# GpSimd's passes at other times, and two of six embedding chunks as fp32r products of high and low parts

### What is the reference?

```python
h = einsum("bnf,fh->bnh", patches, W)            # 512 image tokens, 768 features each
h = concatenate([h, txt], axis=1)                # 1536 tokens in all
# attention on layernorm(h): q, k, v = sigmoid(4 * (batchnorm(x @ W.T) - 1))
qk = heads(q * k) * 16 ** -0.5
vv = einsum("bhnd,bhne->bhde", v, v)
h = h + einsum("bhnd,bhde->bhne", qk, vv) @ Wp.T + bp
# feed-forward on layernorm(h), 1024 hidden features, ternary weights
Wq = sign(W) * minimum(round(abs(W) / gamma), 1) # gamma = mean(abs(W)) + 1e-6
h = h + layernorm(gelu(x @ Wq_fc.T)) @ Wq_proj.T
```

### Which lines change?

The second and the fourth chunk of the embedding are rounded to a high part by ScalarE, VectorE subtracts it for a low part, and TensorE takes the three products high x high, high x low and low x high instead of one in fp32; the order of its products around the transposes changes with it. The warm-up products read a column of -0.5 instead of the ones. GpSimd's additions of the bias and of the row, its powers and its scales stand in another order. On VectorE several small operations and the query-key product have the form with two operations (scalar_tensor_tensor) instead of tensor_scalar or tensor_tensor; two small constants that were computed once are folded into them, and their two operations are gone. One subtraction, att_lo(0, 0), now stands before qkv_affine_end(Q, 1).

```diff
...
+SPLIT_CHUNKS = (1, 3)
...
@@ -192,6 +195,8 @@

         embed, _, _ = place("embed", [P, PATCH_CHUNKS, GROUP + DIM], fp32, at_x2T)
         act_qkv, at_qkv, _ = place("act_qkv", [P, 3 * DIM_CHUNKS, TOKENS])
+        embed_hi, _, after = place("embed_hi", [P, len(SPLIT_CHUNKS), GROUP + DIM], fp32r, at_qkv)
+        embed_lo, _, _ = place("embed_lo", [P, len(SPLIT_CHUNKS), GROUP + DIM], fp32r, after)
...
@@ -612,17 +618,35 @@
                     .then_inc(bank_full[BANK[what]], 1)
...
+            pe.wait_ge(pool_constants, 1)
+            warm = minus_half[:, 0:1].broadcast_to([P, P])
+            for _ in range(WARM_UP_PRODUCTS):
+                pe.matmul(psum[:, 7, 0:P], warm, warm, start=True, stop=True)
             pe.wait_ge(pool_constants, 2)
-            for _ in range(WARM_UP_PRODUCTS):
-                pe.matmul(psum[:, 7, 0:P], ones[:, :], ones[:, :], start=True, stop=True)


             def embed_chunk(f):
                 pe.wait_ge(embed_loaded[f], 16)
                 for t in range(IMAGE_TILES):
-                    last = pe.matmul(psum[:, BANK[("embed", t)], 0:DIM], embed[:, f, P * t:P * (t + 1)],
-                                     embed[:, f, GROUP:GROUP + DIM], start=(f == 0), stop=(f == PATCH_CHUNKS - 1))
-                    if f == PATCH_CHUNKS - 1:
+                    pe.matmul(psum[:, BANK[("embed", t)], 0:DIM], embed[:, f, P * t:P * (t + 1)],
+                                     embed[:, f, GROUP:GROUP + DIM], start=(f == 0), stop=False)
+
+            def embed_highs(j):
+
+                pe.wait_ge(embed_hi_ready, j + 1)
+                for t in range(IMAGE_TILES):
+                    pe.matmul(psum[:, BANK[("embed", t)], 0:DIM], embed_hi[:, j, P * t:P * (t + 1)],
+                              embed_hi[:, j, GROUP:GROUP + DIM], start=False, stop=False)
+
+            def embed_lows(j):
+
+                pe.wait_ge(embed_lo_ready, j + 1)
+                done = j == len(SPLIT_CHUNKS) - 1
+                for t in range(IMAGE_TILES):
+                    dst, at = psum[:, BANK[("embed", t)], 0:DIM], slice(P * t, P * (t + 1))
+                    pe.matmul(dst, embed_hi[:, j, at], embed_lo[:, j, GROUP:GROUP + DIM], start=False, stop=False)
+                    last = pe.matmul(dst, embed_lo[:, j, at], embed_hi[:, j, GROUP:GROUP + DIM], start=False, stop=done)
+                    if done:
                         last.then_inc(bank_full[BANK[("embed", t)]], 1)

             def xnT_group(group):
@@ -630,11 +654,16 @@
                     transpose_xn(k, group)

             first, second, image = order
-            for f in range(5):
-                embed_chunk(f)
+            embed_chunk(0)
+            embed_highs(0)
+            embed_chunk(2)
+            embed_lows(0)
+            embed_highs(1)
+            embed_chunk(4)
+            embed_chunk(5)
             pe.wait_ge(identity_loaded, 16)
             xnT_group(first)
-            embed_chunk(5)
+            embed_lows(1)
             qkv_lows_last(V, 0, first, 0)
             xnT_group(second)
             qkv(V, 1, first)
@@ -809,6 +838,9 @@
...

+            for j, f in enumerate(SPLIT_CHUNKS):
+                act.wait_ge(embed_loaded[f], 16)
+                act.activation(embed_hi[:, j, :], embed[:, f, :], ACT.Copy).then_inc(embed_hi_ready, 1)
             act.wait_ge(text_loaded[0], 16)
...
+            pool.memset(norm_eps[:, :], NORM_EPS).then_inc(eps_ready, 1)
...
@@ -978,11 +1011,9 @@
             pool.wait_ge(proj_bias_loaded, 16)
             for n in range(GROUPS):
                 pool.wait_ge(xn_ready[n], GROUP_TILES)
-            add_bias(range(0, 4))
             bn_rsqrt(qkv_index(K, 0))
-            pool.wait_ge(bn_ready, qkv_index(K, 0) + 1)
-            add_bias(range(4, 7))
             bn_rsqrt(qkv_index(K, 1))
+            pool.wait_ge(bn_ready, qkv_index(K, 1) + 1)
             pool.wait_ge(threshold_ready, 1)
             pool.wait_ge(sign_ready, 2)
             pool.tensor_scalar(down_abs[:, 0:HIDDEN], down_abs[:, 0:HIDDEN], thresholds[:, 1:2], None, ALU.is_gt)\
@@ -992,22 +1023,26 @@
             pool.tensor_tensor(down_sign[:, 0:HIDDEN], down_sign[:, 0:HIDDEN].bitcast(fp32), down_abs[:, 0:HIDDEN], ALU.mult)\
                 .then_inc(down_pool_ready, 1)
             for c in range(DIM_CHUNKS):
+                if c:
+                    add_bias(range(0, 3))
                 bn_rsqrt(qkv_index(Q, c))
                 for group in (second, image) if c == 0 else (image,):
                     pool.wait_ge(sigmoid_ready, GROUPS * qkv_index(Q, c) + order.index(group) + 1)
                     q = act_qkv[:, qkv_index(Q, c), cols(group)]
                     pool.tensor_tensor(q, q, act_qkv[:, qkv_index(K, c), cols(group)], ALU.mult)\
                         .then_inc(qk_pool_ready, 1)
-            add_bias(range(7, TILES))
-            for pair in range(PAIRS):
+            add_bias(range(3, 8))
+            second_norm_scale(0)
+            add_bias(range(8, TILES))
+            for pair in range(1, PAIRS):
                 second_norm_scale(pair)
             shift_h2(0)
+            g_rsqrt(0)
             shift_h2(1)
-            g_rsqrt(0)
             subtract_mean(0)
-            shift_h2(2)
             g_rsqrt(1)
             subtract_mean(1)
+            shift_h2(2)
             g_rsqrt(2)


@@ -1029,8 +1064,8 @@
                     dve.bn_aggr(norm_moments[:, layer, t, :], norm_stats[:, layer, t, :]).then_inc(norm_moment, 1)
                 dve.wait_ge(norm_moment, done + len(tiles))
                 ts = slice(tiles[0], tiles[-1] + 1)
-                dve.tensor_scalar(norm_var[:, layer, ts], norm_moments[:, layer, ts, 1], NORM_EPS, None, ALU.add)\
-                    .then_inc(norm_var_ready, 1)
+                dve.scalar_tensor_tensor(norm_var[:, layer, ts], norm_moments[:, layer, ts, 1], 1.0,
+                                         norm_eps[:, 0:len(tiles)], ALU.mult, ALU.add).then_inc(norm_var_ready, 1)

             def normalise(n, group):
                 dve.wait_ge(norm_rstd_ready, n + 1)
@@ -1071,8 +1106,8 @@
                 dve.wait_ge(bn_stat, len(qkv_stats))
                 dve.bn_aggr(bn_moments[:, j, :], bn_stats[:, j, :]).then_inc(bn_moment, 1)
                 dve.wait_ge(bn_moment, j + 1)
-                dve.tensor_scalar(bn_var[:, j:j + 1], bn_moments[:, j, 1:2], NORM_EPS, None, ALU.add)\
-                    .then_inc(bn_var_ready, 1)
+                dve.scalar_tensor_tensor(bn_var[:, j:j + 1], bn_moments[:, j, 1:2], 1.0, norm_eps[:, 0:1],
+                                         ALU.mult, ALU.add).then_inc(bn_var_ready, 1)

             def ternary_up(k):
                 part = slice(HIDDEN * k, HIDDEN * (k + 1))
@@ -1090,10 +1125,10 @@
             def qkv_affine_end(m, c):
                 j = qkv_index(m, c)
                 dve.wait_ge(bn_rstd_ready, j + 1)
-                dve.tensor_tensor(bn_slope[:, j:j + 1], bn_rstd[:, j:j + 1], bn_gain[:, j:j + 1], ALU.mult)\
-                    .then_inc(bn_slopes, 1)
-                dve.tensor_tensor(bn_minus_slope[:, j:j + 1], bn_rstd[:, j:j + 1], bn_minus_gain[:, j:j + 1], ALU.mult)\
-                    .then_inc(bn_slopes, 1)
+                dve.scalar_tensor_tensor(bn_slope[:, j:j + 1], bn_rstd[:, j:j + 1], SIGMOID_SLOPE, gain4[:, j:j + 1],
+                                         ALU.mult, ALU.mult).then_inc(bn_slopes, 1)
+                dve.scalar_tensor_tensor(bn_minus_slope[:, j:j + 1], bn_rstd[:, j:j + 1], -SIGMOID_SLOPE,
+                                         gain4[:, j:j + 1], ALU.mult, ALU.mult).then_inc(bn_slopes, 1)
                 dve.wait_ge(bn_slopes, 2 * (j + 1))
                 dve.scalar_tensor_tensor(bn_shift[:, j:j + 1], bn_moments[:, j, 0:1], bn_minus_slope[:, j:j + 1],
                                          bn_offset[:, j:j + 1], ALU.mult, ALU.add).then_inc(bn_ready, 1)
@@ -1135,7 +1170,8 @@
                 if i == GROUP_TILES - 1:
                     ts = slice(GROUP_TILES * order[s], GROUP_TILES * (order[s] + 1))
                     dve.wait_ge(g_moment, GROUP_TILES * (s + 1))
-                    dve.tensor_scalar(g_var[:, ts], g_moments[:, ts, 1], NORM_EPS, None, ALU.add).then_inc(g_var_ready, 1)
+                    dve.scalar_tensor_tensor(g_var[:, ts], g_moments[:, ts, 1], 1.0, norm_eps[:, :], ALU.mult, ALU.add)\
+                        .then_inc(g_var_ready, 1)

             def g_lo(s, i):
                 for c in (2 * i, 2 * i + 1):
@@ -1166,9 +1202,17 @@

             first, second, image = order
             dve.wait_ge(text_loaded[0], 16)
+            def embed_low_parts(j):
+                dve.wait_ge(embed_hi_ready, j + 1)
+                dve.tensor_tensor(embed_lo[:, j, :], embed[:, SPLIT_CHUNKS[j], :], embed_hi[:, j, :].bitcast(fp32),
+                                  ALU.subtract).then_inc(embed_lo_ready, 1)
+
+            dve.wait_ge(eps_ready, 1)
+            embed_low_parts(0)
             norm_statistics(0, 0, tiles_of(first))
```

(16 more changed lines are left out.)

### What did one profiled run look like?

The page is one execution under the profiler, slowest core; times in us unless marked ns, Lnnn a source line. Parts: engine busy times, 40 slices in busy tenths (PEclk is TensorE's granted clock), DMA queues, the critical chain, the costliest instruction groups (busy, mean ns, idle before and its releaser), DMA issues.

```text
span 127.5 us, 2538 instructions
## 1 busy us (share of the span) xinstructions
PE 121.9 (96%) x966; PEld 106.6 (84%) x966; DVE 101.7 (80%) x240; ACT 71.4 (56%) x107; POOL 62.9 (49%) x82
## 2 busy tenths in 40 slices
PE   6999999999998999999999999789999999999991
PEld 6888888887886897789987688668899899999990
DVE  0047789998989799769899999998899959995621
ACT  4003869996998460898156588867763556530000
POOL 1005211019495836176239999989957980200000
PEclk9999999999999999999999999999999999999999
DMA  4999992030000300000000000000001110112212
GB/s 132 313 395 397 418 405 78 0 84 1 0 0 3 82 5 5 0 0 5 0 0 0 0 8 3 0 0 0 5 0 41 41 41 5 41 41 82 79 49 82
DMA packets 4620, 9.06 MB, mean 71 GB/s; under 512 B 640, under 2 KB 2688, under 8 KB 4352
## 3 DMA queue, kind: packets, MB, share of 16 engines
q1 hardware_dynamic: 4608, 8.90, 19.8%
HBM read 6.80 MB, written 1.57 MB: 66 GB/s over the span
## 4 chain that ended last, share of the span: by engine, by line
PE 40%; DVE 38%; POOL 7%; DMA 6%; issue 4%; ACT 2%; SPq 2%; DVEq 0%; POOLq 0%; ACTq 0%
PE psum L437 18%; PE psum L443 7%; DMA h<-text_in 6%; DVE bn_stats L1064 5%; DVE g_stats L1130 4%; PE psum L586 4%; PE psum L595 4%; DVE norm_stats L1024 3%; POOL bn_rstd L925 3%; DVE xnT_lo L1049 3%; DVE xn L1038 2%; PE psum L570 2%; DVE x2T_low L1057 2%; PE psum L565 2%; DVE up_sign L1080 2%
## 5 line engine op out<-in xcount | busy, mean ns | idle before, releaser
L437 PE MATMUL psum<-down_sign,gT_hi 128*128 128x256 f32 x96 | 23.6, 286 | 0.0
L437 PE MATMUL psum<-down_sign,gT_lo 128*128 128x256 f32 x96 | 23.3, 283 | 0.0
L806 ACT ACTIVATE gT_hi<-psum,columns 128x512 fp32r<-128x512 f32 x24 | 15.2, 687 | 8.4 <-PE psum L443 8.4
L437 PEld LDWEIGHTS psum<-down_sign,gT_lo 128*128 128x128 f32 x96 | 18.4, 191 | 0.1
L437 PEld LDWEIGHTS psum<-down_sign,gT_hi 128*128 128x128 f32 x96 | 18.3, 191 | 0.1
L1144 DVE SCALAR_TENSOR_TENSOR gT_lo<-psum,columns,gT_hi 128x512 fp32r<-128x512 f32 x24 | 16.8, 742 | 1.6 <-ACT gT_hi L806 1.5
L800 ACT ACTIVATE g<-psum,norm_rstd 128x1024 f32<-128x1024 f32 x12 | 13.4, 1116 | 6.7 <-PE psum L595 6.3
L1130 DVE BATCH_NORM_STATS2 g_stats<-g 128x6 f32<-128x512 f32 x24 | 15.2, 673 | 0.0
L772 ACT ACTIVATE act_qkv<-psum,bn_shift,bn_slope 128x512 f32<-128x512 f32 x18 | 12.7, 779 | 4.4 <-DVE bn_shift L1098 4.4
L1024 DVE BATCH_NORM_STATS2 norm_stats<-h 128x6 f32<-128x256 f32 x20 | 7.3, 413 | 8.6 <-DMA h<-text_in 8.6
L586 PE MATMUL psum<-up_sign,x2T_hi 128*128 128x512 f32 x48 | 13.9, 410 | 0.0
(11 more groups left out here) (113 smaller groups left out, 252.8 us busy)
## 6 DMA issues: line engine op xcount, KB each, us to landing
embed<-embed_in SPq DMA_DIRECT2D x6, 384.0 KB, 5.8
out<-h SPq DMA_DIRECT2D x12, 128.0 KB, 1.7
h<-text_in SPq DMA_DIRECT2D x2, 512.0 KB, 6.7
w_up<-w_up_in SPq DMA_DIRECT2D x1, 1024.0 KB, 9.6
w_down<-w_down_in SPq DMA_DIRECT2D x1, 1024.0 KB, 11.6
w_qkv<-w_qkv_in SPq DMA_DIRECT2D x1, 512.0 KB, 8.4
w_qkv<-w_qkv_in SPq DMA_DIRECT2D x1, 256.0 KB, 7.9
w_proj<-w_proj_in SPq DMA_DIRECT2D x1, 256.0 KB, 11.7
```

The costliest lines, as they stand in the source:

```text
L437: last = pe.matmul(dst, stationary, moving, start=(i == 0), stop=(i == len(pairs) - 1))
L806: act.activation(gT_hi[s % 2][:, c, :], full(("gT", c, order[s])), ACT.Copy, scale=ln_w[:, c:c + 1])\
```

### How long did it take before?

| | before |
|---|---|
| time, median of 3 runs | 129.39 us (129.02 to 130.12) |
| profiled execution, its own time | 129.33 us |
| profiled execution, its span | 127.5 us |
| PE busy | 121.9 us (96%) |
| PEld busy | 106.6 us (84%) |
| DVE busy | 101.7 us (80%) |
| ACT busy | 71.4 us (56%) |
| POOL busy | 62.9 us (49%) |

### What did the forecast say?

TensorE, busy 96% of the span, was taken to bound the kernel where the change acts. +0.8 (late embedding) - 1.4 (epsilon addition) - 0.4 (smaller delays) = -1.0 us gave 128.4 us, range 127.3 to 129.7 us.

### Did it help?

The edit hardly moved the run time (+0.42%).

| | before | after |
|---|---|---|
| time, median of 21 runs each | 129.58 us (129.02 to 130.37) | 130.33 us (129.74 to 131.85) |
| profiled execution, its own time | 129.33 us | 129.74 us |
| profiled execution, its span | 127.5 us | 128.0 us |
| PE busy | 121.9 us (96%) | 121.2 us (95%) |
| PEld busy | 106.6 us (84%) | 106.6 us (83%) |

The ratio is 1.0042, with an interval from 1.0025 to 1.0059: the change makes the kernel slower by about 0.54 us (0.0042 x 129.58). The ratio leaves out the two slowest runs after, 131.71 and 131.85 us at a slightly lower granted clock, while the medians in the table, over all runs, are 0.75 us apart. TensorE has 0.7 us less to do and the kernel is slower all the same, so the question is where TensorE idles. The two profiled spans differ by 0.5 us, close to the measured difference, and can be compared stage by stage.

The account below looks back on a forecast made before the run.

Parts of the forecast that it names:

- a late embedding: Start of the kernel: TensorE waits for the fifth chunk's load, at about 11.4 us, so QKV begins 0.8 us later.
- the addition of epsilon at L1138: VectorE operation beside GpSimd's passes: 1.66 us falls to about 0.2, giving back 1.3 to 1.5 us of time.
- smaller delays of that kind: Other small delays like that of the epsilon addition: some 0.4 us given back, most of it only where TensorE waits.
- GpSimd's new order only gives back: GpSimd in another order, with the other instruction form, was counted only among the returns: -1.4 and -0.4 us.
- VectorE's subtractions fall into its idle time: Embedding split at the start: VectorE's subtractions, about 1 us each, were to fall into its idle time.
- the returns: Time given back by the epsilon addition and smaller delays: -1.4 and -0.4 us in the sum.
- The other side that I had named: Time returned on VectorE doesn't reach TensorE, only the late embedding stays: 130.2 us; no chance of its own given.

### Why was the prediction wrong?

I had said 128.4 us, from +0.8 for a late embedding, -1.4 for the wait that the addition of epsilon at L1138 of the kernel before had caused, and -0.4 for smaller delays of that kind. Measured were 130.33 us against 129.58, by the ratio 0.5 us slower, where I had said 1.0 us faster.

**The main cause.** The step that failed is the claim that GpSimd's new order only gives back. That order holds one line whose cost I had put at nothing and that costs about 1.1 to 1.3%: GpSimd waits for the batch norm of K's second half before its two passes over the down weights. The changed kernel without that line took 128.59 us, ratio 0.9912 against 1.0042 with it (about 1.7 us), and the kernel before with that line alone took 131.32 us, ratio 1.0110 (1.0058 to 1.0163, 1.4 us). In the traces the last 96 products came 1.26 and 1.06 us later with the line than without it. From the kernel before to the changed one the trace reads so: the first pass started 1.1 us later, just behind up_sign, VectorE's comparison of the up weights, and took 4.93 us instead of 2.86; the second pass started 1.65 us later; the power for Q's batch norm, which GpSimd takes only behind it, 1.77 us later; VectorE's gram, which waits for that power, as much later; and TensorE idled 1.50 us before its first product with gram. Of the 1.77 us the line has 1.27: by so much the power came earlier when the line was taken out of the changed kernel. I had read GpSimd's rows for their effect on VectorE and hadn't followed the power that stands behind the passes on GpSimd itself.

**The late embedding: right in its mechanism, a little too small.** I had forecast that the load of the embedding's fifth chunk would be waited for, that it would land at 11.4 us and QKV start at 16.9 us, 0.8 us later. It was 11.43 and 17.09 us. From the fifth chunk's start to QKV it took 5.66 us and not the 5.46 that I had added up, and the 0.2 us between them fit a wait for VectorE's low part of the first transposes, which the trace of the changed kernel without the wait line names (0.18 us just before QKV). The start in one trace moves with the loads, by 0.78 us in a kernel whose embedding wasn't changed, so the size rests on the times: the split alone made the kernel 1.1 us slower (1.0084), though it takes work from TensorE. Moving the low products from behind the fifth chunk to before it brought the ratio to 1.0051 (1.0031 to 1.0071), against 1.0093 (1.0061 to 1.0124) on the same chip with them behind it: probably better, but the intervals overlap.

**"VectorE's subtractions fall into its idle time": not so.** The first stands behind the wait for the text in VectorE's list, ran at 8.14 us and delayed the text statistics by 0.8 us. That wasn't the limit: with the subtraction moved ahead of that wait the ratio stayed at 1.0093. The second one, at 12.60 us, ran beside GpSimd's power of the second text group, which took 1.66 us (12.76 us) instead of 1.01. The low part that QKV waited for stands behind both on VectorE, so the 0.2 us above may be theirs; no run took the second subtraction away by itself.

**The addition of epsilon and the smaller delays: the size was right, the reason only half.** The addition took 0.16 us instead of 1.66 and TensorE's 1.28 us of idle time went; between the second product with gram and the last 96 products 1.49 us came back. I had named the new instruction form and GpSimd's order; with GpSimd's order alone and the old form it took 0.17 us, and the same 1.49 us came back, so the order is enough. In the new order no GpSimd pass runs beside it. The delays between QKV and gram gave 0.9 us where I had put 0.4.

**The sum again, with measured terms.** The split alone +1.1 us, GpSimd's whole order alone -0.5 us: +0.6 us together, and +0.5 us was measured. Each of the two parts is known to some 0.3 or 0.4 us only. That leaves nothing visible for the new forms; they were not run by themselves. Without the wait the same change came to -1.1 us, close to the -1.0 us of the prediction, in part by luck: the split costs more than the +0.8 I had given it, and the returns, about -2.2 us, were larger than the -1.8. The other side that I had named, 130.2 us, lies near the measured time but for another reason: it had the returns lost on their way to TensorE, and they did arrive. The range ended at 129.7 us, because I had the returns as certain and only their passage to TensorE as doubtful.

**Why the pass got longer.** The Trainium skill, "SBUF — State Buffer", section "Who interferes with whom", says that a VectorE instruction with two SBUF inputs and a GpSimd instruction that reads SBUF exclude each other, and that issue order decides who waits. The traces agree in who waits. Before the change the pass started at 37.26 us, 0.05 us before bn_slope, a VectorE operation on one element; the pass kept its 2.86 us and bn_slope took 1.08 us instead of 0.16. After it the pass started at 38.36 us, 0.18 us behind up_sign, and was itself longer by 2.07 us, not far from the 2.29 us that up_sign still had to run; the VectorE subtraction behind up_sign (w_proj_lo) then took 1.52 us instead of 0.68. The Trainium skill, "SBUF — State Buffer", section "SBUF: two separate sides", says that whichever starts first gets the shared port pair for its whole instruction. There the measurement differs for this pass: bn_slope was through at 38.39 us and up_sign ran its normal 2.47 us from 38.63, while the pass went on until 40.12 us (GpSimd's ends are rough in a profile).

### What carries over to other kernels?

When an engine's passes are moved or held back, follow what stands behind them in that engine's own list to the next consumer on the bounding engine: here a wait that gave TensorE 0.65 us early on made a GpSimd pass 2.1 us longer and a power behind it 1.0 to 1.3 us later. Where loads arrive in a fixed order, count the work that stands behind the last load that is waited for: here cheaper work in front of it only lengthened the wait, and the 0.87 us of products moved behind it were paid. And try the parts of a mixed change one at a time: this one held about +1.1 us for the split, +1.4 for the wait, and -1.9 for the rest of GpSimd's order (-0.5 for the whole of it, less the +1.4), if the parts simply add up.

### What did the runs show of the hardware that was not expected?

Two forms of the same small operation were treated differently beside the same GpSimd pass (down_sign, 128x1024, two inputs). The bn_var of one element per partition as a TENSOR_SCALAR with one SBUF input took 0.15 us at 43.61 us beside the pass of 42.85 us (the kernel before with the wait line), and as a SCALAR_TENSOR_TENSOR with two SBUF inputs 1.62 us, until 0.01 us behind the pass's end (the changed kernel). The form that the change brings in is thus the one that waits for GpSimd. But a TENSOR_SCALAR can wait too. In the kernel before, two of them stand beside the same GpSimd additions:

```profile
34.64 2.13 POOL L932 TENSOR_TENSOR h<-h,proj_bias 128x256 f32<-128x256 f32 x3 [0.59 <-DVE bn_shift L1098]
...
36.22 0.15 DVE L1074 TENSOR_SCALAR bn_var<-bn_moments 128x1 f32<-128x1 f32 x1
36.30 0.50 DVE L1217 TENSOR_SCALAR thresholds<-absmeans 128x2 f32<-128x2 f32 x1
```

The one with one element per partition took 0.15 us. The one with two took 0.50 us, up to the end of the additions (36.80 against 36.77 us), and 0.16 us in the changed kernel with no GpSimd pass beside it. The one with four that adds epsilon at L1138 took 1.66 us beside GpSimd's row additions. So the name of the form alone does not tell which waits. The Trainium skill, "VectorE: DVE Perf Modes", section "Mode 2×_2P", states that a tensor_scalar within SBUF can read its one tensor through both ports when its outermost dimension above size one is even (or odd and equal in source and destination). Two and four elements meet that, a single one has no such dimension, and these traces agree with it (0.50 and 1.66 us against 0.15 us).

The ternary comparison on GpSimd has one of two lengths in every run: 2.86 or 2.87 us when it started before up_sign (the kernel before, the three kernels with only the split, the changed kernel without the wait), and 4.93 us when it started 0.18 us behind it (the changed kernel, the kernel before with the wait, the kernel before with GpSimd's new order).
